# Another static order of steps on four engines, in a two-sequence transformer kernel

### What is the reference?

```python
x = x + 0.5 * _L0_ffn_ref(_layernorm(x, axis=-1), ...)   # ffn0: mixture of 8 experts, top 2 by sigmoid + bias
x = x + _L0_attn_ref(_layernorm(x, axis=-1), ...)        # attn0: 16 heads, rotary half, one null key
x = x + 0.5 * _L0_ffn_ref(_layernorm(x, axis=-1), ...)   # ffn0 again, same weights
x = x + 0.5 * _L1_ffn_ref(_layernorm(x, axis=-1), ...)   # ffn1: 8 experts twice as wide, top 2 by softmax
x = x + _L1_attn_ref(_layernorm(x, axis=-1), ...)        # attn1: 16 heads, relative positions
x = x + 0.5 * _L1_ffn_ref(_layernorm(x, axis=-1), ...)   # ffn1 again
# ffn0, dense over the experts:
h = jnp.square(jax.nn.relu((xf * w_t[:, None]) @ wu.T)); acc = acc + h @ wd.T
```

### What was edited?

The strings in `TURNS` are others. Each has as many digits of each kind as before, so each engine runs the same generators to their end; what differs is how the streams and the weight and constant work follow one another. No instruction, buffer or size is changed otherwise.

```diff
--- before.py
+++ after.py
@@ -83,24 +83,24 @@
 
 TURNS = {
     "vector": (
-        "003303333303312323331122100301003030100000001110001111101011100111000101000110000010000111010111011111111111"
-        "000010011101000000000010001101101011100111011010000110000100101000000000100011011100111111111000100110111001"
-        "100000110100001000100000000000111001111101111010110111001011111011000110111100110001011010010100100100101110"
-        "111111111111111111"),
+        "003333003333333021103030010003033200120021011010011111101111000111000011000110000000000011011111111111111111"
+        "000000100100110000000100100101011101110111011100001100010010010100010110110000100001111010111100110110010011"
+        "000111000101000000110010100011101001111111111000111101011111110110011000001000010101000100110001010110011101"
+        "011011011111111111"),
     "scalar": (
-        "202202222021010333333100130300100010000001011111011101111001000011111111000000000000010001101110100111111011"
-        "111110100100100000000000100001101111111011110111100000100000000010000010000000000101111011001111100111101011"
-        "111111111110101010001000101001000000000101010110101011100111111101100100000100000100001001010010110111111111"
-        "1111111111111111"),
+        "202022222020000100000003013000013111011313011113101111131000000131111111000000000000000000100011111111111011"
+        "111101101001000001000000010001011110111111011111100100000000010000100010100101010100100001111011110011000101"
+        "111111111111110111100000000001000100011111001101111101111100100000100000010000100001010010101010011001111111"
+        "1101111111111111"),
     "gpsimd": (
-        "012222222222002201210010000211211110002000001101111111010001011001000000000000010111111111111111000000010000"
-        "011111111111"),
+        "010020102212100000211211121200002200000222112111101112100001110100000000120011000110011111111111000010000011"
+        "001011111111"),
     "tensor": (
-        "000002100011110000011001000010100000000100011000011111011111011111111111101000100000000101011001101011110100"
-        "010010110001000100001111100110111101111110011100111000110010010000010000000000000000001001001110111111111101"
-        "101110111111101010011000001000000000000000010000100000000000000001000000000101011110111011111111111011111111"
-        "111000011100111001101111111110001111111010000110000000100000000001111101001010011101011111001110110101100011"
-        "110001000111100000110011001100010010000000100000100000100010010001101100010110111111111111111111111111111111"
+        "000000000100002000000010100000000010100110111011111101111110111111111111101000010000001001100010100001100011"
+        "011000101001100110010001011011101111101110111011011011001000100000000100010000000000001010010111111110011111"
+        "011111111111101101100010000000000000001000000100001000101001010011101000100011000000000110111110111101111110"
+        "111111001110101111100011111001111011110001100001000111101001000000110110010101111111111100011110111001111001"
+        "110010010100000100001000000000100000001100000010010010101011001101010101101110111110001111100001101111111111"
         "11111111111111111"),
 }
 
```

### Where does the old version spend its time?

How to read it: one execution, slowest core, us unless ns; L and a number is a source line. 1 busy time by engine, 2 the same in 40 slices (tenths; PEclk the granted TensorE clock), 3 DMA queues, 4 the chain that set the end, 5 groups by cost and what they waited for, 6 DMA issues and landing times.

```text
span 330.7 us, 5990 instructions; the slowest of 8 cores (325.0 to 330.7 us)
## 1 busy us (share of the span) xinstructions
PE 271.7 (82%) x1992; PEld 227.4 (69%) x1992; DVE 243.0 (73%) x856; ACT 194.4 (59%) x387; POOL 134.2 (41%) x182
## 2 busy tenths in 40 slices
PE   2242499878698978978899979997979799999996
PEld 1132398746475646967899959985646568999995
DVE  4669988678980157568798876788776887698773
ACT  4417598844077424847778467741761266867872
POOL 1006956861067521304166556643000103563763
PEclk9999999996555595879999989999755559999999
DMA  7999800000000000000039998000000000000000
GB/s 152 228 242 307 179 10 1 2 2 0 0 3 2 0 0 2 1 2 1 0 59 122 119 126 89 1 3 1 2 0 1 2 0 1 2 2 1 19 1 18
DMA packets 15688, 14.07 MB, mean 43 GB/s; under 512 B 1504, under 2 KB 13608, under 8 KB 15656
## 3 DMA queue, kind: packets, MB, share of 16 engines
q1 hardware_dynamic: 15656, 13.68, 23.9%
HBM read 12.36 MB, written 1.31 MB: 41 GB/s over the span
## 4 chain that ended last, share of the span: by engine, by line
PE 64%; DVE 22%; ACT 4%; issue 4%; SPq 3%; DMA 2%; POOL 0%; DVEq 0%; POOLq 0%
PE s_banks L227 6%; PE s_banks L510 6%; PE s_banks L228 6%; PE s_banks L229 6%; PE s_banks L257 6%; PE s_banks L251 5%; PE s_banks L252 5%; PE s_banks L566 4%; DVE s_junk L726 4%; PE s_banks L517 2%; PE s_banks L237 2%; PE s_banks L538 2%; DVE s_wparts L442 2%; PE s_banks L578 2%; SPq L963 2%
## 5 line engine op out<-in xcount | busy, mean ns | idle before, releaser
L356 POOL TENSOR_TENSOR s_h_lo<-s_h,s_h_hi 128x512 fp32r<-128x512 f32 x56 | 73.2, 1312 | 85.8 <-ACT s_h L338 79.7
L333 ACT ACTIVATE s_h_hi<-s_scaled 128x512 fp32r<-128x512 f32 x96 | 60.4, 632 | 24.4 <-DVE s_scaled L384 18.0
L384 DVE SCALAR_TENSOR_TENSOR s_scaled<-s_banks,b,s_wb 128x256 f32<-128x256 f32 x128 | 55.0, 476 | 14.9 <-PE s_banks L229 11.8
L227 PE MATMUL s_banks<-s_x_hi,ffn_up_hi 128*128 128x256 f32 x192 | 62.4, 325 | 3.0 <-DVE s_scaled L379 1.2
L228 PE MATMUL s_banks<-s_x_lo,ffn_up_hi 128*128 128x256 f32 x192 | 56.8, 296 | 0.0
L229 PE MATMUL s_banks<-s_x_hi,ffn_up_lo 128*128 128x256 f32 x192 | 56.7, 295 | 0.0
L251 PE MATMUL s_banks<-s_h_hi,ffn_down_hi 128*128 128x256 f32 x192 | 51.4, 289 | 0.0
L252 PE MATMUL s_banks<-s_h_hi,ffn_down_lo 128*128 128x256 f32 x192 | 50.1, 283 | 0.0
L338 ACT ACTIVATE s_h<-s_scaled 128x512 f32<-128x512 f32 x76 | 47.1, 620 | 0.0
L227 PEld LDWEIGHTS s_banks<-s_x_hi,ffn_up_hi 128*128 128x128 f32 x192 | 39.8, 207 | 5.1 <-DVE s_scaled L379 1.5
L257 PE MATMUL s_banks<-s_h_lo,ffn_down_hi 128*128 128x256 f32 x192 | 39.9, 289 | 0.8 <-DVE s_h_lo L394 0.5
(11 more groups left out here) (159 smaller groups left out, 542.6 us busy)
## 6 DMA issues: line engine op xcount, KB each, us to landing
ffn_up_raw<-in_up SPq DMA_DIRECT2D x4, 512.0 KB, 11.1
ffn_down_raw<-in_down SPq DMA_DIRECT2D x4, 512.0 KB, 12.4
table_k<-curves_dram SPq DMA_DIRECT2D x16, 128.0 KB, 7.8
table_q<-curves_dram SPq DMA_DIRECT2D x16, 128.0 KB, 10.7
ffn_up_raw<-in_up SPq DMA_DIRECT2D x4, 256.0 KB, 6.7
ffn_down_raw<-in_down SPq DMA_DIRECT2D x4, 256.0 KB, 7.9
curves_dram<-s_curves SPq DMA_DIRECT2D x4, 256.0 KB, 13.0
wqkv<-in_wqkv SPq DMA_DIRECT2D x2, 192.0 KB, 3.9
```

Of the source, the lines that this page charges most:

```text
L227: mm(u, f.up_hi[:, k, :], m.x_hi[:, :], start=True, stop=False)
L333: nc.scalar.activation(m.h_hi[:, j % NH, :], m.scaled[:, j % NS, :], rounded).then_inc(s.hi_full, 1)
L356: nc.gpsimd.tensor_tensor(m.h_lo[:, j % NH, :], m.h[:, j % NH, :], m.h_hi[:, j % NH, :].bitcast(fp32), ALU.subtract).then_inc(s.lo_pool, 1)
L384: i = v.scalar_tensor_tensor(out=m.scaled[:, j % NS, k * T:(k + 1) * T], in0=s.ps[:, j % NU, k * T:(k + 1) * T], scalar=f.b1[:, 2 * j + k: ...
```

### How fast was the old version?

| | us |
|---|---|
| median of 3 runs | 333.35 |
| lowest, highest | 330.57, 333.71 |
| the profiled execution, its time | 332.49 |
| its span on the slowest core (core 6) | 330.7 |
| TensorE matmuls busy | 271.7 (82%) |
| VectorE busy | 243.0 (73%) |
| ScalarE busy | 194.4 (59%) |
| GpSimd busy | 134.2 (41%) |

### Faster or slower?

The edit saved 5.9% of the run time.

| | before | after |
|---|---|---|
| median, us | 333.53 (4 runs, 330.57 to 338.86) | 313.03 (4 runs, 312.55 to 313.63) |
| profiled execution, its time | 332.49 | 312.55 |
| its span on the slowest core | 330.7 | 310.8 |
| TensorE busy (not busy in the span) | 271.7 (59.0) | 264.6 (46.2) |
| VectorE busy | 243.0 | 233.3 |

The kernel is faster: ratio 0.9414, 95% interval 0.9350 to 0.9478, 20.5 us between the medians. Medians and ranges are of all runs, ratios and their intervals of the fast runs alone, without those in which the cores of one die ran longer at a lower granted clock. The prediction was 326 us, 316 to 335: the direction was right, and the gain is nearly three times the forecast.

The account below looks back on a forecast made before the run. It took the start to be bound by TensorE's own order, with the rest of the program unchanged. From 333.35 us it took 8 us for the start and added 1 us for the moved splits: 326 us, range 316 to 335.

Parts of the forecast that it names:

- That TensorE is held by its order in the first 40 us, not short of work: Start, TensorE: its own order holds it, busy 6.83 us from 20 to 40 us and 19.54 us from 40 to 60.
- Which step holds it: Start, TensorE's list: stream 1's weight transpose L274 stands too early and waits 10.50 us for stream 1's routing on VectorE.
- GpSimd slows VectorE: Stream 1's routing: beside GpSimd's second-layer weight splits of 1.27 us, L430 takes 1.24 us instead of 0.29.
- The end of stream 1's first FFN 8 us earlier: End of the start: stream 1's first FFN, ending at 66.27 us before, was to end 8 us earlier.
- an estimated 2.5 us: Start: about 2.5 us of the 10.50 lost again, since VectorE, busy 18.16 of 20 us, must feed the work.
- Nothing counted behind the start: Rest of the program after the start: attention, FFN and last FFN were given no gain.
- alike in kind: Later lists: attention at half clock, FFN at full clock, last FFN near TensorE's limit, so nothing was counted.
- the term of the start, 8 us: Gain in the sum from stream 1's first FFN ending earlier: 8 us.
- The moved splits cost 1 us: Later work: eleven GpSimd splits and their ScalarE partners fall beside it, mostly waiting for TensorE; 1 us charged.
- The way that was forecast for a slower kernel: First attention: eleven moved splits each hold VectorE's score maxima about 0.95 us, 10.5 in all, near 336 us; slower 0.14.

### Why was the prediction right in direction and far too small?

The kernel became faster for two reasons. In the start stream 0's first FFN no longer stands behind stream 1's routing and the splits of the second layer's weights: its first rounding runs at 18.59 us instead of 38.16, and stream 1's first FFN ends 9.8 us earlier. Behind it the later lists take 10.1 us less on the profiled cores; which of their steps does that is open.

- **That TensorE is held by its order in the first 40 us, not short of work: right.** From 20 to 40 us it was busy for 6.83 us with 30 matmuls before the change and for 16.75 us with 116 after.
- **Which step holds it: right for the hold that ends last, and the others under it were not seen.** The prediction named one step in TensorE's list, stream 1's transpose of the routing weights (L274), which waits 10.50 us for a routing that GpSimd's splits slow. ScalarE's list was not looked at. It had six splits of the second layer's weights ahead of stream 0's first rounding, done at 34.84 us, and then waited 3.04 us for L274 as well. The first rounding of stream 0 shows the layers: 38.16 us in the old kernel, 34.79 with GpSimd's subtractions replaced by fills, 30.04 with the splits of ScalarE and GpSimd moved late and nothing else, 18.59 in the new kernel. The main cause in the start is therefore that several lists hold stream 0 at once, and taking away one or two of them did not free it. ScalarE's part is shown from the other side: with its splits alone put back into the new lists the kernel took 329.25 us instead of 313.03, with a routing as fast as in the new kernel (L430 0.29 us in both). The last 11.5 us, from 30.04 to 18.59, belong to the rest of the order, and no run splits them. With the splits moved late in the old lists VectorE still does constants and stream 1's routing ahead of stream 0's first scaling, which then starts at 29.17 us instead of 17.50 in the new kernel, and ScalarE copies stream 0's broadcast routing weights (L304) at 21.70 us instead of 16.82, behind a step of stream 1 that waits 4.92 us for TensorE.
- **GpSimd slows VectorE: right as a mechanism, small as a price.** Without the subtractions L430 took 0.29 us instead of 1.24 and L274's wait fell from 10.50 to 3.54 us, but the old kernel gained only 4.7 us between the medians (329.41 beside 334.13), 5 to 8 us by the interval of the ratio.
- **The end of stream 1's first FFN 8 us earlier: near.** Its last transpose starts at 55.11 us instead of 66.27, 11.2 us earlier; the update of x behind it at 57.0 instead of 66.8, 9.8 us. The 8 us were a wait of 10.50 us that goes less an estimated 2.5 us, so they were 2 to 3 us too low. That they came near is in part luck, since the wait that the sum started from was only the last of several holds.
- **Nothing counted behind the start: the step that failed.** The prediction put the whole rest of the program at nothing because the lists are alike in kind there. From the end of stream 1's first FFN to the end of the kernel the old lists need 261.2 us and the new ones 251.1. It is not a carried lead: with a bad start (ScalarE's splits put back) the new lists still need 252.1. Old lists from the end of the first attention on cost 8.1 us of the gain, from the end of the second ffn0 on 4.3 us, from the end of the second attention on 0.2 us, which is nothing. About 10 us of the 20.5 were left out here, and the term of the start, 8 us, was 2 us low. A part of the 10 us goes with the clock of the core that was slowest before, whose first attention took 59.9 us at 0.64 where four other cores took 56.9 us at 0.68: at the median of the eight cores the stretch takes 258.3 and 251.2 us, 7.1 us less.
- **The moved splits cost 1 us: neither shown nor refuted.** On the slowest cores the new first attention is as long as the old one (58.9 us against 59.9), but at the median of the eight cores it is 2.1 us longer (59.0 against 56.9), with 11.3 us more for GpSimd to do on the slowest cores; the new order also puts 16 more matmuls there. In the old lists the same move made the kernel slower, 338.67 us beside 333.44, by an attention of 66.9 us. The way that was forecast for a slower kernel, splits that hold VectorE's score maxima (L726), is refuted: these take 411 ns in the old kernel, 412 in the new one and 411 in the slower one.
- **What stays open.** What the later lists do better is settled only as to the place. The first attention and the second ffn0 together, with 605 matmuls in either kernel, take 101.7 us before and 93.9 after (98.8 and 94.0 at the median of the eight cores), the rest of the kernel 159.6 and 157.2 (159.5 and 157.2). Behind stream 1's first FFN the windows of the old kernel (first) and of the new one (second), with the columns length, busy us and instructions of TensorE, weight loads, VectorE, ScalarE and GpSimd, clock and DMA, are:

```profile
66.80:328.00 261.20, 234.27 (x1753) 194.97 (x1751) 191.71 (x729) 153.67 (x312) 101.12 (x144) 0.81 0.17 18
```

```profile
57.00:308.10 251.10, 226.84 (x1754) 191.09 (x1754) 191.76 (x730) 153.19 (x314) 115.10 (x154) 0.81 0.17 19
```

  The clock is the same (0.81), as many matmuls (1753 and 1754) need 7.4 us less busy time, and TensorE's time without a matmul falls only from 26.9 to 24.3 us. So no single long wait of TensorE accounts for it, and which of the changed steps does it was not tried one by one.

### What carries over to other kernels?

When several streams are laid into static lists, look for the step that every engine's list puts ahead of the stream that could go on, and do it for all engines: here three lists held stream 0 at once. With GpSimd's subtractions replaced by fills its first FFN ended 3.5 us earlier, with the splits of two engines moved late 6.6 us, with the whole new order 13.0 us. Preparation for a later stage that waits for a DMA belongs behind the steps that are ready, on the engine that both need; moved by itself it made the old kernel slower (338.67 us beside 333.44), so the rest of the order has to fit it. And a change of the whole order is read stage by stage over the whole run, and on all cores where their clocks differ: "alike in kind" is no count.

### What did the runs show of the hardware that was not expected?

GpSimd's subtraction of two SBUF tiles beside VectorE lengthens a two-input VectorE operation from 0.29 to 1.24 us (its own length is 1.27), while a fill by GpSimd left it at 0.29. The small casts of the routing (L442) took 0.19 us alone and 1.20 us beside subtractions. The score maxima (L726) did not lengthen beside the same subtractions: 411 ns before, 412 after, with more of these subtractions in their stretch.

The granted clock differs between runs of nearly the same work: in the first attention it was 0.64 over 59.8 us in the old kernel, 0.50 over 66.9 us with the splits moved late, and 0.59 over 58.9 us in the new one, each with some 350 to 365 matmuls. It differs as much between the cores of one execution: with the splits moved late from 0.50 to 0.65, and the same attention took 66.9 us on the first of these cores and 61.9 on the last.
